# First layer's weights moved to ScalarE's DMA queue; first batch loaded and measured in two column halves

### What does this kernel compute?

```python
def _L0_xattn_ref(x_c, x_s, Wn, bn, Wm, bm, Wl, bl, Wo, bo):
    def _inorm(x):
        m = jnp.mean(x, axis=-1, keepdims=True)
        v = jnp.var(x, axis=-1, keepdims=True)
        return (x - m) * jax.lax.rsqrt(v + EPS)
    Mn = _conv1x1(Wn, bn, _inorm(x_c))
    Mm = _conv1x1(Wm, bm, _inorm(x_s))
    A = jax.nn.softmax(jnp.einsum('bct,bcs->bts', Mn, Mm), axis=-1)
    Ml = _conv1x1(Wl, bl, x_s)
    Mo = jnp.einsum('bcs,bts->bct', Ml, A)
    return _conv1x1(Wo, bo, Mo) + x_c
...
x = _L0_xattn_ref(x, ctx_2048, ...)
x = _L1_xattn_ref(x, ctx_2048, ...)
x = _L2_xattn_ref(x, ctx_2048, ...)
x = _L3_xattn_ref(ctx_2048, x, ...)
```

### What was edited?

The four weights are issued on ScalarE's queue, behind `cols`, and both behind the warm-up exponential. Context and `x` of batch 0 are each loaded as two halves of 256 columns with a semaphore each, so SyncE issues four loads ahead of batch 1 instead of three. VectorE takes `bn_stats` of each half and aggregates both. The fold follows the first `Mn` product instead of the first `Mm`, and the spins go from 12 to 10 ahead of the first product and from 2 to 0 behind the first `Mn`.

```diff
-SPINS = {"fold": 12, "Mm": 0, "Mn": 2, "high": 0}
+SPINS = {"fold": 10, "Mm": 0, "Mn": 0, "high": 0}
...
-            for b in range(B):
+            left, right = slice(0, D // 2), slice(D // 2, D)
+            sp.dma_start(c_sb[:, 0, left], a["ctx"][0][:, left]).then_inc(l0.half_loaded[0], 16)
+            sp.dma_start(c_sb[:, 0, right], a["ctx"][0][:, right]).then_inc(l0.c_loaded[0], 16)
+            sp.dma_start(core.x[:, 0, left], a["x"][0][:, left]).then_inc(l0.half_loaded[1], 16)
+            sp.dma_start(core.x[:, 0, right], a["x"][0][:, right]).then_inc(l0.x_loaded[0], 16)
+            for b in range(1, B):
                 sp.dma_start(c_sb[:, b, :], a["ctx"][b]).then_inc(l0.c_loaded[b], 16)
                 sp.dma_start(core.x[:, b, :], a["x"][b]).then_inc(l0.x_loaded[b], 16)
-                if b == 0:
-                    sp.dma_start(l0.w_sb[:, :, :], a["l0_weights"]).then_inc(l0.w_loaded, 16)
...
                 if w == "V":
+                    if b == 0:
+                        pe_once.wait_ge(l0.half_loaded[0], 16)
                     pe_once.wait_ge(l0.c_loaded[b], 16)
...
-                if w == "Mm" and b == 0:
+                if w == "Mn" and b == 0:
                     pe_once.wait_ge(core.cols_loaded, 16)
                     pe.matmul(sc[2][:, 0:P], l0.Wl, l0.WoT, start=True, stop=True)
...
-            act.dma_start(core.cols[:, :], a["cols"]).then_inc(core.cols_loaded, 16)
-
             act_once.wait_ge(l0.made, 1)
             act.activation(core.warm[:, :], core.half[:, :], ACT.Exp)
+            act.dma_start(core.cols[:, :], a["cols"]).then_inc(core.cols_loaded, 16)
+            act.dma_start(l0.w_sb[:, :, :], a["l0_weights"]).then_inc(l0.w_loaded, 16)
...
-                dve_once.wait_ge(loaded[b], 16)
-                dve.memset(l0.carrier[:, 2 * w:2 * w + 1], 0.0)
-                dve.bn_stats(l0.stats[:, w, b, :], src[:, b, :]).then_inc(l0.stats_done, 1)
...
+                if b == 0:
+                    dve_once.wait_ge(l0.half_loaded[w], 16)
+                    dve.bn_stats(l0.half_stats[:, w, 0, :], src[:, 0, 0:D // 2]).then_inc(l0.halves_done, 1)
+                    dve_once.wait_ge(loaded[0], 16)
+                    dve.bn_stats(l0.half_stats[:, w, 1, :], src[:, 0, D // 2:D]).then_inc(l0.halves_done, 1)
+                    dve_once.wait_ge(l0.halves_done, 2 * n)
+                    dve.memset(l0.carrier[:, 2 * w + 1:2 * w + 2], 0.0)
+                    dve.bn_aggr(l0.mv[:, w, 0, :], l0.half_stats[:, w, :, :].rearrange("p h s -> p (h s)")).then_inc(l0.aggregated, 1)
+                else:
...
```

More of the change, by code:

```diff
@@ L293, in __init__ @@
         self.stats, self.mv = sb("stats", [P, 2, B, 6]), sb("mv", [P, 2, B, 2])
+        self.half_stats = sb("half_stats", [P, 2, 2, 6])
         self.shift = sb("shift", [P, 2, B])
@@ L296, in __init__ @@
         self.w_loaded, self.x_loaded, self.c_loaded = sem("w_loaded"), [sem(f"x_loaded{b}") for b in range(B)], [sem(f"c_loaded{b}") for b in range(B)]
+        self.half_loaded, self.halves_done = [sem(f"half_loaded_{what}") for what in "cx"], sem("halves_done")
         self.masks_loaded, self.masks_made, self.cleared, self.made, self.aux_ready = (
@@ L1111, in column_variance @@
                 n = 2 * b + w + 1
-                dve_once.wait_ge(loaded[b], 16)
-                dve.memset(l0.carrier[:, 2 * w:2 * w + 1], 0.0)
-                dve.bn_stats(l0.stats[:, w, b, :], src[:, b, :]).then_inc(l0.stats_done, 1)
-                dve_once.wait_ge(l0.stats_done, n)
-                dve.memset(l0.carrier[:, 2 * w + 1:2 * w + 2], 0.0)
-                dve.bn_aggr(l0.mv[:, w, b, :], l0.stats[:, w, b, :]).then_inc(l0.aggregated, 1)
+                if b == 0:
[7 more added lines that the diff above has]
+                else:
+                    dve_once.wait_ge(loaded[b], 16)
+                    dve.memset(l0.carrier[:, 2 * w:2 * w + 1], 0.0)
+                    dve.bn_stats(l0.stats[:, w, b, :], src[:, b, :]).then_inc(l0.stats_done, 1)
+                    dve_once.wait_ge(l0.stats_done, n - 2)
+                    dve.memset(l0.carrier[:, 2 * w + 1:2 * w + 2], 0.0)
+                    dve.bn_aggr(l0.mv[:, w, b, :], l0.stats[:, w, b, :]).then_inc(l0.aggregated, 1)
                 dve_once.wait_ge(l0.aggregated, n)
```

### Where does the old version spend its time?

One profiled execution on the slowest core, in us unless ns is written; L12 is line 12 of the kernel. 1 busy time (PEld: TensorE's weight loads), 2 busy tenths in 40 slices (PEclk: granted clock), 3 DMA queues, 4 the chain that ended last, 5 costly groups with the idle time before them and its releaser, 6 DMA issues.

```text
span 395.5 us, 8690 instructions; the slowest of 8 cores (393.6 to 395.5 us)
## 1 busy us (share of the span) xinstructions
PE 378.3 (96%) x3184; PEld 319.1 (81%) x3184; DVE 256.5 (65%) x1030; ACT 229.5 (58%) x762; POOL 236.4 (60%) x221
## 2 busy tenths in 40 slices
PE   8799998799998998999999999989999999999997
PEld 6457795598887997798898789977779998888886
DVE  4888648998989788656434744666883798731312
ACT  3687629999888966858446657677673531201100
POOL 2486866989674549879224529777876866650000
PEclk9999999999999999999999999999999999989999
DMA  7814363323310002633301002220412033500002
GB/s 211 249 52 91 101 155 112 102 62 131 84 31 27 2 2 68 177 110 106 103 2 56 0 2 65 69 86 8 74 55 89 19 108 106 161 0 0 2 0 106
DMA packets 9657, 29.46 MB, mean 74 GB/s; under 512 B 1168, under 2 KB 1552, under 8 KB 9616
## 3 DMA queue, kind: packets, MB, share of 16 engines
q1 hardware_dynamic: 9472, 28.91, 25.8%
q10 hardware_dynamic: 144, 0.02, 0.0%
HBM read 27.87 MB, written 1.05 MB: 73 GB/s over the span
## 4 chain that ended last, share of the span: by engine, by line
PE 78%; DVE 7%; POOL 6%; ACT 5%; issue 4%
PE t_mm L85 14%; PE t_mm L87 14%; PE t_mm L86 14%; PE t_mm L886 8%; PE t_sc L876 4%; PE t_o L896 4%; PE t_sc L85 3%; PE t_sc L87 3%; PE t_sc L86 3%; POOL t_probs L1369 3%; POOL w_lo L178 3%; PE t_o L930 3%; ACT t_probs L1065 2%; PE t_mm L810 2%; PE t_mm L763 1%
## 5 line engine op out<-in xcount | busy, mean ns | idle before, releaser
L1369 POOL TENSOR_TENSOR t_probs<-t_probs,t_recip 128x512 f32<-128x512 f32 x96 | 102.3, 1069 | 63.7 <-DVE t_recip L1217 63.0
L178 POOL TENSOR_TENSOR w_lo<-stage,w_hi 128x512 fp32r<-128x512 f32 x74 | 97.5, 1337 | 25.6 <-DVE w_hi L171 20.1
L1065 ACT ACTIVATE t_probs<-t_masked,t_neg_max 128x128 f32<-128x128 f32 (+1 forms) x256 | 106.1, 420 | 6.5 <-DVE t_neg_max L1210 4.0
L1210 DVE CUSTOM_DVE_ANT_0 t_masked<-t_sc,mask 128x128 f32<-128x128 f32 (+1 forms) x256 | 67.2, 319 | 9.2 <-issue 9.1
L85 PE MATMUL t_mm<-turned_hi,w_hi 128*128 128x256 f32 x240 | 70.9, 296 | 0.6 <-DVE turned_lo L1156 0.6
L87 PE MATMUL t_mm<-turned_hi,w_lo 128*128 128x256 f32 x240 | 67.8, 283 | 0.0
L86 PE MATMUL t_mm<-turned_lo,w_hi 128*128 128x256 f32 x240 | 67.8, 282 | 0.0
L886 PE MATMUL t_mm<-identity,t_probs 128*128 128x128 f32 x384 | 58.1, 278 | 6.5 <-POOL t_probs L1369 5.3
L886 PEld LDWEIGHTS t_mm<-identity,t_probs 128*128 128x128 f32 x384 | 43.2, 141 | 20.1 <-POOL t_probs L1369 10.5
L1049 ACT ACTIVATE t_probsT<-t_mm 128x512 f32<-128x512 f32 x62 | 36.8, 594 | 31.9 <-PE t_mm L886 31.8
L1065 ACT ACTIVATION_READ_ACCUMULATOR t_probs<-t_masked,t_neg_max 128x1 f32 x256 | 49.2, 192 | 0.0
(11 more groups left out here) (175 smaller groups left out, 801.6 us busy)
## 6 DMA issues: line engine op xcount, KB each, us to landing
stage<-in_weights SPq DMA_DIRECT2D x37, 512.0 KB, 3.8
stage<-in_ctxT SPq DMA_DIRECT2D x4, 512.0 KB, 4.8
t_rows<-in_rows SPq DMA_DIRECT2D x2, 768.0 KB, 6.1
l_c_sb<-in_ctx SPq DMA_DIRECT2D x4, 256.0 KB, 6.1
x_cur<-in_x SPq DMA_DIRECT2D x4, 256.0 KB, 6.1
t_r<-in_ctx SPq DMA_DIRECT2D x2, 512.0 KB, 6.3
out<-t_probsT SPq DMA_DIRECT2D x3, 256.0 KB, 2.1
t_r<-in_rows SPq DMA_DIRECT2D x1, 512.0 KB, 6.7
```

Of the source, the lines that this page charges most:

```text
L178: pool.tensor_tensor(lo, source(self.stage(n)), as_f32(hi), ALU.subtract).then_inc(self.lo_done, 1)
L1065: last = act.activation(probs[:, t % RING, cols], masked[:, t % RING, cols], ACT.Exp, scale=-1.0, bias=neg_max[:, t % RING, n:n + 1], accu ...
L1210: last = dve.tensor_tensor_reduce(out=masked[:, t % RING, cols], in0=sc[t % TOGETHER][:, cols], in1=mask, scale=-1.0, scalar=-MASKED, op0= ...
L1369: pool.tensor_tensor(p, p, recip[:, t % RING, 0:H].unsqueeze(2).to_broadcast([P, H, BANK // H]), ALU.mult).then_inc(scaled, 1)
```

### How long did it take before?

| what | value |
|---|---|
| time, median of 3 (lowest, highest) | 396.13 us (396.03, 396.79) |
| profiled execution, its own time | 397.34 us |
| its span on the slowest core | 395.5 us |
| TensorE busy | 378.3 us (96%) |
| VectorE busy | 256.5 us (65%) |
| ScalarE busy | 229.5 us (58%) |
| GpSimd busy | 236.4 us (60%) |

### What did the forecast say?

TensorE bounds the whole kernel (96% busy), but loads, then VectorE, bound the first 8 us, where the change acts. The terms sum to 0.2 to 0.8 us off: 396.13 - 0.5 = 395.6 us, range 394.8 to 396.4.

### Faster or slower?

The edit cost 0.77% of the run time.

The change made the kernel slower: 399.1 us (median of 6 executions, 398.73 to 399.38) against 396.08 us before (median of 6), a ratio of 1.0077 with a 95% interval of 1.0067 to 1.0087. The profiled execution took 399.17 us. Some executions, one of the six of the kernel before (417.81 us) and many of the later ones, ran some per cent longer, the later ones with cores at a lower granted clock; ratios and later times leave them out, so that of some kernels the time of one execution is told, and of one none.

The account below looks back on a forecast made before the run.

Parts of the forecast that it names:

- The context's statistics end about 0.3 us sooner.: VectorE's start on batch 0: with split loads a half costs about 0.35 us, so the context's statistics end about 0.3 us sooner.
- The half loads of x are issued 0.4 to 0.9 us later than x was, and eat part of that.: SyncE's loads of batch 0: later issue of x's halves, by 0.4 to 0.9 us, takes part of the context's 0.3 us gain.
- Both norms 0.2 to 0.4 us sooner: Batch 0's norms, following the statistics of context and x: both expected 0.2 to 0.4 us sooner.
- The weights, issued near 2.7 us.: The weights' load on the second queue: issued near 2.7 us instead of 1.64.
- 6.4 to 7.4 us by their 4.7 us: The weights' landing, given a 4.7 us load: at 6.4 to 7.4 us, which may hold the first matmul.
- Batch 1's context lands 0 to 0.7 us sooner: Batch 1's context load: weights leave its queue, but it is issued about 0.5 us later; lands 0 to 0.7 us sooner.
- The sum is 0.2 to 0.8 us off at 8 us.: The terms together at the start of batch 1's statistics, near 8 us: 0.2 to 0.8 us saved.
- The slack of 0.7 us: VectorE's remainders behind the first matmul: some 0.7 us of slack if late weights hold that matmul.
- Moving the fold and dropping spins frees TensorE, which isn't the limit there.: TensorE in the first 8 us: freed by the moved fold and fewer dummy products, but not the limit; no size given.
- Carried through an unchanged rest.: Everything after the start: the gain at 8 us reaches the end unchanged, 396.13 - 0.5 = 395.6 us.
- The way to a slower time that I named: Queues share badly: batch 1's context lands 0.8 us later, VectorE's chain slips with it, 396.9 us; chance of slower 0.12.

### Why was the prediction wrong?

I had forecast 395.6 us, 0.5 us faster; the kernel took 399.1 us, 3.0 us slower. The main cause is the place of the weights' load in the order of issue over both queues. ScalarE issued it at 1.43 us, ahead of both halves of `x` (1.64 and 2.11 us). `x`'s statistics then started at 7.37 us in the mean of the cores instead of 5.02, and VectorE, in order, held both norms behind them. With the weights put back on SyncE's queue behind `x` (issued at 2.58 us) and all else as changed, they started at 5.70 us, and one execution took 397.82 us, 0.6 us over the kernel before on that chip. Order, not the second queue, makes the difference: with the old kernel's whole loads kept and the same load issued at 1.45 us, behind `x` (1.18), the time didn't change (ratio 1.000, 0.9985 to 1.0015); with it issued at 0.73 us, ahead of `x`, the old kernel lost as much as the change did (1.0081, 1.0056 to 1.0105). Those two kernels differ in the place of one line. The earlier place held up the context too (5.61 us instead of 3.70), but `x` itself landed at 7.2 us instead of 4.7.

- "The context's statistics end about 0.3 us sooner." Right in kind, and too small: on core 5 they ended at 4.02 us, 1.0 us sooner than before. A half took 0.43 us and not the 0.35 I had taken, though a second half started 0.35 us behind the first. Nothing came of it, as the chain went through `x`.
- "The half loads of x are issued 0.4 to 0.9 us later than x was, and eat part of that." This is the step that failed. The issue times were right (0.46 and 0.93 us later on the sequencer), but I let the landing slip by the same amount. `x` was complete 2.9 us later in the mean (7.5 instead of 4.6 us) and its statistics started 2.35 us later, since it now stood behind 256 KB of weights.
- Both norms 0.2 to 0.4 us sooner: they came 2.4 us later in the mean (8.48 instead of 6.03 us for the context's). This term was wrong without the weights too: with them back on SyncE's queue behind `x`, `x` was complete at 6.0 us, its statistics started 0.7 us later than before and the context's norm 0.8 us later (6.83).
- "The weights, issued near 2.7 us." Wrong, and it hid the failure: I took the issue to wait for the table load and the exponential that stand ahead of it. The trace shows the table load from 0.74 to 2.02 us and the weights issued at 1.43, in the middle of it. At 2.7 us they would have stood behind `x` in my own sum. Their landing at "6.4 to 7.4 us by their 4.7 us" has only its upper end from that sum (2.7 + 4.7); they landed at 7.1 in the mean, issued at 1.43. I had charged their competition to batch 1's context alone.
- Batch 1's context lands 0 to 0.7 us sooner: it landed at 8.4 us in the mean, and at 8.3 before: not sooner. It no longer mattered, as VectorE came to it at 10.53 us.
- "The sum is 0.2 to 0.8 us off at 8 us." It doesn't follow from its own terms. Batch 1's statistics wait for the later of VectorE and their load, and with the load 0 to 0.7 us sooner the gain is 0 to 0.7 us. The slack of 0.7 us that I gave VectorE's remainders behind the first matmul is in none of the rows I named. That the start of batch 1's statistics sets the first row maxima was right: 5.4 us lay between them before (8.50 and 13.90) and with the clock kept up (10.59 and 15.99), but 6.45 in the changed kernel (10.53 and 16.98).
- "Moving the fold and dropping spins frees TensorE, which isn't the limit there." Half right. The ten dummy products ended at 5.7 us and TensorE idled until 9.76; the clock fell to its 1.2 GHz level and the first matmul took 2.04 us instead of 1.10. With 18 dummy products and `x` just as late, the first row maxima started 1.0 us sooner (15.99 instead of 16.98 us). TensorE wasn't the limit where the data were in time; when they were late its clock became a part of the chain. The Trainium skill, "TensorE: Matmul & The Clock Gate", section "Part 1: The HAM clock gate", gives two levels by how busy the array has been, 1.2 and 2.4 GHz. The trace agrees: 2.04 us at 0.50, 1.10 us at 1.00.
- "Carried through an unchanged rest." Right, for a loss as for a gain: 2.7 us between the latest cores at the first row maxima, 3.0 us at the end, and 380 us from there to the end on every core of the changed kernel.
- The way to a slower time that I named, two queues sharing so badly that batch 1's context lands 0.8 us later (396.9 us), was near it only in kind: a second queue alone cost nothing (1.000), and what its early load hit was batch 0's `x`, with three times that.

The Trainium skill, "DMA: Bandwidth & Descriptors", section "Issuing engines are not separate DMA queues", says that loads from ScalarE's and SyncE's queues run on the same 16 DMA engines and interleave, and that a second queue saves only issue time. The runs agree: a second queue brought no gain where it did no harm (1.000), and what it loaded went at the cost of what was issued after it on the other queue.

What stays open is why bandwidth slackens. In the kernel before it did so from 4 to 5 us (101 GB/s in the mean of the cores, after 305 from 3 to 4). With the halves it did so from 3 to 4 us (165 GB/s after, 142 with the weights back on SyncE's queue), but with whole loads and the weights moved behind `x` on the second queue only from 5 to 6 (85 GB/s). That the halves bring it forward, and that this is what they cost `x` by themselves, is an argument from these windows, not shown by a run of its own. Nor was the halves' kernel run with the weights on ScalarE's queue and issued behind `x`.

### What carries over to other kernels?

Write down the order of issue over all queues together, with the times of the trace, and see which load passes which; a shift of half a microsecond can be worth several if it lets 256 KB go ahead of the load that the chain needs. A DMA issue that stood behind an activation in the program went out before that activation ran here (1.43 against 2.03 us), so don't count on the activation to hold a load back; a load that must go later needs a wait on a semaphore. Dummy products that keep TensorE's clock up must last until the latest time at which the data come, not the best one: at most 1.99 us of idling left it at 1.00 on all eight cores of one kernel, but 1.93 us cost it on one core of another (core 3 of the kernel with only weights and `cols` moved, where the first matmul pair took 2.06 us).

### What did the runs show of the hardware?

- Half of `x` (128 KB), issued 0.21 us behind a load of 256 KB on the other queue, landed 6.3 us after its issue (core 5; 4.6 to 6.3 over the cores); all of `x` (256 KB), issued 0.27 us ahead of that load, landed 3.1 us after its issue (core 5; 3.1 to 4.0).
- With the kernel before's whole loads and the weights on ScalarE's queue, the one issued first landed first: `x` at 4.7 us and the weights at 7.5 in the mean with `x` ahead, the weights at 5.8 and `x` at 7.2 with the weights ahead.
- ScalarE's queue took a DMA issue at 1.01 and one at 1.43 us while its table load ran from 0.74 to 2.02 us.
- A `bn_stats` of 256 columns takes 0.43 us and one of 512 takes 0.69, and where the data were there the second half started 0.35 us behind the first, so that the two together took 0.76 us.
- At the start of the kernel before, the loads ran at 266 to 349 GB/s from 3 to 4 us and fell to 23 to 240 GB/s from 4 to 5 us, on each of the eight cores.
